# Gate bias as an identity product, cross-attention weights asked for later, expert numbers read a tile ahead

**Profiler page.** One profiled execution on the slowest core, in us unless ns is written; L12 is line 12 of the kernel. 1 busy time (PEld: TensorE's weight loads), 2 busy tenths in 40 slices (PEclk: granted clock), 3 DMA queues, 4 the chain that ended last, 5 costly groups with the idle time before them and its releaser, 6 DMA issues.

```text
span 454.6 us, 10886 instructions
## 1 busy us (share of the span) xinstructions
PE 413.6 (91%) x3844; PEld 330.4 (73%) x3844; DVE 353.4 (78%) x810; ACT 247.0 (54%) x707; POOL 131.8 (29%) x246
## 2 busy tenths in 40 slices
PE   3899899999799999999999999999999899799992
PEld 2667667786677869678687877867869689687861
DVE  5889999777896997798699799889876565146774
ACT  3255577676463645555475464654554344265662
POOL 6165224204313122232122133033021110345442
PEclk9999999999699999999999999999999999989997
DMA  6943525845243102113011122121100200222221
GB/s 189 293 166 123 169 93 167 261 154 183 82 141 94 48 25 71 52 44 94 2 48 59 48 71 64 32 82 45 39 13 13 71 18 8 71 69 60 70 81 58
DMA packets 27602, 39.44 MB, mean 87 GB/s; under 512 B 4000, under 2 KB 21664, under 8 KB 27552
## 3 DMA queue, kind: packets, MB, share of 16 engines
q1 hardware_dynamic: 24416, 28.24, 19.7%
q0 software_dynamic: 3136, 10.52, 7.5%
HBM read 25.12 MB, written 13.63 MB: 85 GB/s over the span
## 4 chain that ended last, share of the span: by engine, by line
PE 71%; DVE 17%; ACT 4%; issue 4%; DMA 2%; POOL 1%; SPq 1%; POOLq 0%; DVEq 0%; ACTq 0%
PE b_ps L1680 7%; PE xyz L1524 7%; PE xyz L1567 6%; PE xyz L1553 5%; PE b_ps L1432 4%; PE b_ps L1433 4%; PE b_ps L1434 4%; PE b_ps L1683 3%; DVE mx L1167 3%; DVE E L1169 3%; PE xyz L1432 2%; PE xyz L1782 2%; PE xyz L1784 2%; PE xyz L1434 2%; PE xyz L1433 2%
## 5 line engine op out<-in xcount | busy, mean ns | idle before, releaser
L1167 DVE TENSOR_REDUCE mx<-xyz 128x8 f32<-128x512 f32 x64 | 43.7, 682 | 6.3 <-PE xyz L1524 6.0
L1169 DVE TENSOR_TENSOR E<-xyz,mx 128x512 f32<-128x512 f32 x64 | 44.2, 691 | 2.2
L1524 PE MATMUL xyz<-kT,qT 32*64 32x128 f32 (+1 forms) x768 | 41.1, 320 | 4.2 <-ACT qT L834 1.6
L876 ACT ACTIVATE th<-b_ps,mrh 128x256 f32<-128x256 f32 (+1 forms) x45 | 20.1, 448 | 36.2 <-PE b_ps L1683 34.8
L1553 PE MATMUL xyz<-cst,E 128*128 128x128 f32 x256 | 35.4, 277 | 3.8 <-ACT E L807 1.8
L1680 PE MATMUL b_ps<-w_gu_hi,ms_hi 128*128 (+2 forms) x90 | 37.1, 413 | 0.4 <-DVE hid L1253 0.3
L1553 PEld LDWEIGHTS xyz<-cst,E 128*128 128x128 f32 x256 | 29.0, 140 | 10.3 <-ACT E L840 3.9
L1567 PEld LDWEIGHTS xyz<-vb,kT 128*64 128x64 f32 x1024 | 32.7, 140 | 4.6 <-issue 3.7
L1524 PEld LDWEIGHTS xyz<-kT,qT 32*64 32x64 f32 x768 | 20.1, 130 | 21.2 <-PE xyz L1524 10.9
L1567 PE MATMUL xyz<-vb,kT 128*64 128x18 f32 (+1 forms) x1024 | 35.0, 220 | 0.5 <-DVE kT L1219 0.2
L1680 PE MATMUL b_ps<-w_gu_lo,ms_hi 128*128 (+2 forms) x90 | 33.4, 371 | 0.0
(11 more groups left out here) (347 smaller groups left out, 1199.4 us busy)
## 6 DMA issues: line engine op xcount, KB each, us to landing
qkv_rows<-qrow SPq DMA_DIRECT2D x13, 384.0 KB, 2.6
xm<-h_rows SPq DMA_DIRECT2D x17, 128.0 KB, 2.1
h_rows<-xm SPq DMA_DIRECT2D x17, 128.0 KB, 2.0
x_sb<-in_x_dram SPq DMA_DIRECT2D x8, 256.0 KB, 2.8
out_dram<-over_gu_lo SPq DMA_DIRECT2D x16, 128.0 KB, 1.7
xq<-x_rows SPq DMA_DIRECT2D x13, 128.0 KB, 2.8
over_gu_hi<-in_x_dram SPq DMA_DIRECT2D x3, 512.0 KB, 7.6
ctxT_a<-in_ctxT_dram SPq DMA_DIRECT2D x8, 128.0 KB, 2.9
```

Source lines behind the costliest of these rows:

```text
L876: act.activation(th[i % 2][:, 0:w], m_banks(m)[j % 2][:, 0:w], ACT.Tanh, scale=mrh[:, m % 2:m % 2 + 1]).then_inc(S["th_ready"], 1)
L1167: dve.tensor_reduce(mx[:, t, heads], s, AX.X, ALU.max).then_inc(max_ready, 1)
L1169: dve.tensor_tensor(E[t][:, b * 512:(b + 1) * 512].rearrange("p (h k) -> p h k", k=SEQ), s, mx[:, t, heads].unsqueeze(2).to_broadcast([P, ...
L1524: last = pe.matmul(xy[t][q, hp, o:o + w], qT[t][rows, c, q], kT[t][rows, (2 * c + b) * w:(2 * c + b + 1) * w], start=not masked, stop=True ...
```

**Starting point.**

| what | value |
|---|---|
| time, median of 3 runs (lowest to highest) | 457.08 us (456.4 to 460.51) |
| profiled execution: its own time, span | 456.76 us, 454.6 us |
| busy over the span: TensorE (PE), VectorE (DVE), ScalarE (ACT), GpSimd (POOL) | 413.6, 353.4, 247.0, 131.8 us |
| chain that ended last, shares: PE, DVE, ACT, issue | 71%, 17%, 4%, 4% |
| 0 to 10 us: PE, DVE busy; DMA share | 2.71, 4.95 us; 0.62 |
| 10 to 20 us: the same | 7.15, 8.67 us; 0.88 |
| 30 to 40, 40 to 50, 50 to 60, 60 to 70 us: DVE busy | 9.56, 9.46, 9.55, 9.83 us |
| 400 to 410, 410 to 420, 420 to 430, 430 to 440 us: PE busy | 10.00 us each |
| 440 to 455 us: PE, DVE busy | 5.79, 8.50 us |

**Task.**

```python
vm = expert_mask(token_type_ids)[..., None]
x = rms_norm(hidden_states, ln_in_w)
mixed = jnp.where(vm, x @ v_qkv, x @ l_qkv)
# q, k, v with rotary positions, causal attention in 16 heads
hidden_states = residual + jnp.where(vm, ctx @ v_dense, ctx @ l_dense)
# cross-attention to encoder_outputs through cq_w, ckv_w, cdense_w
mi = rms_norm(hidden_states, ln_post_attn_w)
v_out = silu(mi @ v_gate) * (mi @ v_up) @ v_down
l_out = silu(mi @ l_gate) * (mi @ l_up) @ l_down
hidden_states = hidden_states + jnp.where(vm, v_out, l_out)
# second layer
memory_proj = einsum('bme,de->bmd', memory, W_mem)
attn = softmax(einsum('bnd,bmd->bnm', hidden_states, memory_proj) / sqrt(D))
memory_context = einsum('bnm,bmd->bnd', attn, memory_proj)
gate = sigmoid(einsum('bnf,df->bnd', concat([hidden_states, memory_context]), W_gate) + b_gate)
fused = hidden_states + gate * memory_context
return rmsnorm(fused, norm_w)
```

**Modification.** The bias of the last layer's gate is added by VectorE into a buffer in tiles 0 to 9 as before; in tiles 10 to 15 TensorE multiplies the identity with the broadcast bias into the same bank, and ScalarE takes the tanh straight from the bank. `load_wb` (the second layer's weights) moves from the SyncE list of `W0` to `W1`, `load_wa` (the cross-attention weights) behind the first four split weights, and `load_x:0` from `W1` to the end of `W0`. The lists of `W0` are reordered on all engines. The expert number of a tile is read after the transposes of the tile before (`q_T`) and after the first gate-up products of the slot before (`gu0`).

```diff
+BIAS_PE = 10
...
             ("W0", dict(
                 sp="""
-                    load_types:0 load_ln:0 q_in:0 load_rk:0 q_in:1 load_w:0 load_id:0 load_wa:0 load_w:1 load_w:2
-                    load_w:3 load_zero:0 load_xs:1 load_w:4 q_in:2 load_w:5 load_w:7 q_in:3 load_ca:0 load_wb:0
-                    load_cst:0 load_xs:2 load_xs:3 q_in:4 load_w:6 q_in:5 q_in:6 q_in:7""",
+                    load_types:0 load_rk:0 load_ln:0 q_in:0 load_id:0 q_in:1 q_in:2 load_w:0 load_w:1 load_w:2
+                    load_w:3 load_wa:0 load_zero:0 load_cst:0 load_xs:1 load_xs:2 load_w:4 load_xs:3 load_w:5
+                    load_ca:0 q_in:3 q_in:4 q_in:5 q_in:6 load_w:7 load_w:6 q_in:7 load_x:0""",
...
                 dve="""
-                    route_t:0 pos:0 rank:0 wsplit:0 q_T:0 rank2:0 table:0 wsplit:1 wsplit:2 wsplit:3 q_out:0 q_T:1
...
+                    route_t:0 pos:0 rank:0 table:0 rank2:0 q_T:0 wsplit:0 wsplit:1 wsplit:2 wsplit:3 q_T:1 rank3:0
...
                 pe="""
-                    rank:0 q_T:0 q_T:1 table:0 q_v:0 q_qk:0 q_qk:1 q_v:1 q_v:2 q_qk:2 q_T:2 q_qk:3 q_v:3 q_qk:4 q_v:4
-                    qkT:0 qkT:1 score_a:0 score:0 score_a:1 q_v:5 score:1 q_qk:5 probT:0 probT:1 q_T:3 pv:0 q_v:6 pv:1
...
+                    q_T:0 rank:0 table:0 q_T:1 q_qk:0 q_T:2 q_v:0 q_v:1 q_qk:1 q_qk:2 q_v:2 q_qk:3 q_v:3 q_qk:4 qkT:0
+                    score_a:0 score:0 qkT:1 score_a:1 q_v:4 score:1 probT:0 q_qk:5 q_v:5 probT:1 q_T:3 pv:0 q_qk:6
...
             ("W1", dict(
                 sp="""
-                    load_x:0 load_w:9 q_st:8 load_w:8 q_in:8 q_in:9 q_st:9 q_st:10 load_ca:2 q_st:11 load_w:10
+                    load_w:9 q_in:8 q_st:8 load_w:8 q_in:9 load_wb:0 q_st:9 q_st:10 load_ca:2 q_st:11 load_w:10
...
(in L1, VectorE's list loses gate:10 to gate:15)
...
             def gate(n, t):                                  # ScalarE
                 u, turn = late_set(n, t)
-                act.wait_ge(S["zb_ready"], tl(n, t))
-                act.activation(z[u], z[u], ACT.Tanh, scale=0.5).then_inc(S["tz_ready"], 1)
+                if index(n, t) < BIAS_PE:
+                    act.wait_ge(S["zb_ready"], tl(n, t))
+                    act.activation(z[u], z[u], ACT.Tanh, scale=0.5).then_inc(S["tz_ready"], 1)
+                else:
+                    act.wait_ge(S["gate_ps"], tl(n, t))
+                    act.activation(z[u], L[u][:, H:2 * H], ACT.Tanh, scale=0.5).then_inc(S["tz_ready"], 1)
...
+            def q_load(s):
+                q_expert[q_first(s)] = pe.value_load(expert_q[0:1, s:s + 1], min_val=0, max_val=1)
+
+            def m_load(m):
+                expert[m] = pe.value_load(expert_i[0:1, m:m + 1], min_val=0, max_val=1) if m < N_TILES else 1
+
             def q_T(n, t):
...
                 if k == 0:
                     pe.wait_ge(S["rank_step"], RANK_EXPERT)
-                if 0 <= k < N_SORT:
-                    q_expert[q_first(s)] = pe.value_load(expert_q[0:1, s:s + 1], min_val=0, max_val=1)
+                    q_load(s)
...
                 last.then_inc(S["qT_ps"], 1)
+                if 0 <= k < N_SORT - 1:
+                    q_load(s + 1)
...
             def miT(n, t):
                 if m == 0:
...
-                expert[m] = pe.value_load(expert_i[0:1, m:m + 1], min_val=0, max_val=1) if m < N_TILES else 1
+                    m_load(m)
...
             def gu(j):
...
                     last.then_inc(S["gu_ps"], 1)
+                    if j == 0 and m < N_SLOT - 1:
+                        m_load(m + 1)
...
             def gate(n, t):                                  # TensorE
                 pe.matmul(L[u], mcT[u], w_memT[:, :], start=True, stop=False, skip_group_check=True)
+                if index(n, t) >= BIAS_PE:
+                    pe.wait_ge(S["ld_wb"], 16 * 6)
+                    pe.matmul(L[u][:, H:2 * H], ident, b_gate[:, :], start=False, stop=False, skip_group_check=True)
                 for c in range(HC):
                     last = pe.matmul(L[u][:, H:2 * H], h3T[u][:, c, :], w_gate[:, c, :], start=False, stop=(c == HC - 1), skip_group_check=True)
```

More of the change, by code:

```diff
@@ L383, in xattn_kernel @@
                 sp="""
-                    load_types:0 load_ln:0 q_in:0 load_rk:0 q_in:1 load_w:0 load_id:0 load_wa:0 load_w:1 load_w:2
-                    load_w:3 load_zero:0 load_xs:1 load_w:4 q_in:2 load_w:5 load_w:7 q_in:3 load_ca:0 load_wb:0
-                    load_cst:0 load_xs:2 load_xs:3 q_in:4 load_w:6 q_in:5 q_in:6 q_in:7""",
+                    load_types:0 load_rk:0 load_ln:0 q_in:0 load_id:0 q_in:1 q_in:2 load_w:0 load_w:1 load_w:2
+                    load_w:3 load_wa:0 load_zero:0 load_cst:0 load_xs:1 load_xs:2 load_w:4 load_xs:3 load_w:5
+                    load_ca:0 q_in:3 q_in:4 q_in:5 q_in:6 load_w:7 load_w:6 q_in:7 load_x:0""",
                 act="""
-                    q_sq:0 q_sq:1 q_T:0 wsplit:0 wsplit:1 q_T:1 wsplit:2 wsplit:3 q_out:0 q_T:2 q_out:2 q_sq:2 q_sq:3
-                    wsplit:4 rope:0 qkT:0 qkT:1 q_out:4 score:0 wsplit:5 probT:0 score:1 probT:1 q_T:3 rope:1 q_out:6
+                    q_T:0 wsplit:0 q_sq:0 wsplit:1 q_T:1 wsplit:2 wsplit:3 q_out:0 q_sq:1 q_T:2 q_out:2 rope:0 q_sq:2
+                    qkT:0 wsplit:4 wsplit:5 qkT:1 q_out:4 score:0 probT:0 score:1 q_T:3 probT:1 q_sq:3 rope:1 q_out:6
                     ctxT:0 q_sq:4 q_T:4 ctxT:1 q_out:8 q_T:5 q_sq:5 wsplit:6 q_sq:6 h1T:0 h1T:1 dense:0 dense:1
@@ L393, in xattn_kernel @@
                 dve="""
-                    route_t:0 pos:0 rank:0 wsplit:0 q_T:0 rank2:0 table:0 wsplit:1 wsplit:2 wsplit:3 q_out:0 q_T:1
-                    rank3:0 q_out:1 q_out:2 rope:0 q_T:2 q_out:3 rope:1 masks:0 qkT:0 qkT:1 q_out:4 score:0 score:1
-                    q_out:5 probT:0 probT:1 q_T:3 rank4:0 pv:0 wsplit:4 q_out:6 ctxT:0 pv:1 q_out:7 wsplit:5 q_T:4
+                    route_t:0 pos:0 rank:0 table:0 rank2:0 q_T:0 wsplit:0 wsplit:1 wsplit:2 wsplit:3 q_T:1 rank3:0
+                    q_out:0 q_T:2 q_out:1 q_out:2 rope:0 q_out:3 masks:0 qkT:0 rope:1 wsplit:4 qkT:1 score:0 q_out:4
+                    score:1 q_out:5 probT:0 probT:1 q_T:3 wsplit:5 pv:0 rank4:0 q_out:6 ctxT:0 q_out:7 pv:1 q_T:4
                     ctxT:1 q_out:8 rank5:0 q_T:5 dense:0 dense:1 q_out:9 rank6:0 q_T:6 cscore:0 q_out:10 cscore:1
@@ L400, in xattn_kernel @@
                 pool="""
-                    q_sq:0 q_sq:1 x_sort:4 x_sort:5 rope:0 x_sort:6 rope:1 q_sq:2 x_sort:7 x_sort:8 x_sort:9 x_sort:10
+                    q_sq:0 q_sq:1 x_sort:4 x_sort:5 rope:0 x_sort:6 x_sort:7 rope:1 q_sq:2 x_sort:8 x_sort:9 x_sort:10
                     x_sort:11 x_sort:12 x_sort:13 x_sort:14 x_sort:15 q_sq:3 q_sq:4 q_sq:5 dense:0 q_sq:6 dense:1""",
                 pe="""
-                    rank:0 q_T:0 q_T:1 table:0 q_v:0 q_qk:0 q_qk:1 q_v:1 q_v:2 q_qk:2 q_T:2 q_qk:3 q_v:3 q_qk:4 q_v:4
-                    qkT:0 qkT:1 score_a:0 score:0 score_a:1 q_v:5 score:1 q_qk:5 probT:0 probT:1 q_T:3 pv:0 q_v:6 pv:1
-                    q_qk:6 ctxT:0 q_qk:7 q_v:7 q_T:4 ctxT:1 q_v:8 q_qk:8 q_T:5 dense:0 dense:1 q_v:9 h1T:0 h1T:1
+                    q_T:0 rank:0 table:0 q_T:1 q_qk:0 q_T:2 q_v:0 q_v:1 q_qk:1 q_qk:2 q_v:2 q_qk:3 q_v:3 q_qk:4 qkT:0
+                    score_a:0 score:0 qkT:1 score_a:1 q_v:4 score:1 probT:0 q_qk:5 q_v:5 probT:1 q_T:3 pv:0 q_qk:6
+                    pv:1 ctxT:0 q_v:6 q_qk:7 q_v:7 q_T:4 ctxT:1 q_v:8 q_qk:8 q_T:5 dense:0 dense:1 q_v:9 h1T:0 h1T:1
                     cproj:0 cproj:1 q_T:6 cscore_a:0 cscore_a:1 cscore:0 cscore:1 q_v:10 q_qk:9 cprobT:0 q_T:7 q_qk:10
@@ L589, in xattn_kernel @@
                     mscore:11 fin:1 attnT:10 gate:7 fuse:7 mscore:12 mscore:13 attnT:11 fin:2 fin:3 mscore:14 attnT:12
-                    attnT:13 gate:8 fin:4 fuse:8 mscore:15 attnT:14 attnT:15 gate:9 gate:10 fin:5 fin:6 fuse:9 gate:11
-                    fin:7 fuse:10 fuse:11 fin:8 fin:9 fin:10 gate:12 gate:13 fin:11 fuse:12 gate:14 fuse:13 gate:15
-                    fuse:14 fuse:15 fin:12 fin:13 fin:14 fin:15""",
+                    attnT:13 gate:8 fin:4 fuse:8 mscore:15 attnT:14 attnT:15 gate:9 fin:5 fin:6 fuse:9 fin:7 fuse:10
+                    fuse:11 fin:8 fin:9 fin:10 fin:11 fuse:12 fuse:13 fuse:14 fuse:15 fin:12 fin:13 fin:14 fin:15""",
                 pool="""
```

**Forecast.** The prediction took TensorE to set the end in the last 50 us, and VectorE the chain up to about 66 us. It summed 457.1 + 2.1 - 2.5 - 0.8 = about 455.9 us and predicted 455.7 us, range 451.5 to 460.0.

**After the run.** The edit cost 0.94% of the run time.

| what | before | after |
|---|---|---|
| time, median | 456.74 us | 461.93 us (461.43 to 462.23, 4 runs) |
| ratio to the kernel before, 95% interval | 1 | 1.0094 (1.0060 to 1.0128) |
| profiled execution: its own time, span | 456.76 us, 454.6 us | 461.71 us, 459.6 us |
| busy: PE, DVE, ACT, POOL | 413.6, 353.4, 247.0, 131.8 us | 416.3, 353.1, 245.7, 131.1 us |

The kernel is slower by about 0.9% of 457 us, some 4.3 us, and lies outside the range that was given. (The two medians are 5.2 us apart; this text goes by the ratio, here and in the experiments.)

A forecast was written before the change was run, and what follows sets the result against it.

The forecast's parts named there:

- the tail: Last 50 us, set by TensorE: six identity products add 2.6 us, VectorE's last addition saves 0.4, costing about 2.1 us.
- the start: Kernel start: second split weight, awaited 2.2 us by TensorE, is asked for earlier; 0.8 us gained despite more ranking before splits.
- The reads: Expert numbers read earlier in TensorE's stream: 2.5 us gained of 7.2 us idle before both helpers' transposes.
- 5.4 us at 11 places and 1.8 us at 6: Idle time no releaser explains, before the transposes of both helpers; 2.5 us of the 7.2 counted as gain.
- mostly covered: In TensorE's stream: queued transposes or first gate-up products should mostly hide the expert-number reads placed behind them.
- The way to a slower kernel: Reads stay exposed, start order delays first products about 2.5 us, plus the tail's 2.1: 461.7 us; slower by over 1%: 0.12.

**Why the prediction was wrong.**

It forecast 455.7 us, no change to slightly faster, and the kernel took 461.93 us. It summed +2.1 us for the tail, -2.5 us for reading the expert numbers earlier and -0.8 us for the start (from 457.1 us that makes 455.9). The main cause of the slowdown is two costs of nearly the same size, both in TensorE's stream: the six identity products (put alone into the kernel before: ratio 1.0041, +1.9 us) and the reads of the qkv tiles' expert numbers, now behind the transposes of the tile before (alone: ratio 1.0042, +1.9 us). With these reads put back to their old place the changed kernel took 459.48 us, ratio 1.0062 in place of 1.0094. The reordered start adds about 1.1 us (alone: 1.0023, from 1.0001 to 1.0044), and the reads for the MLP slots nothing that can be measured (alone: 1.0001).

**The tail was right.** The prediction took TensorE for the limit there and VectorE for the one that follows. So it is: each identity product costs TensorE 0.43 us, six cost 2.6 us, and of VectorE's six additions only what stands behind TensorE's last product counts. What comes off the end was put at 0.4 us and measured 0.8 us: 3.8 us from TensorE's last product to the last VectorE instruction before, 3.0 us after. By the trace that is +1.8 us, for a forecast +2.1.

**The reads were wrong, and this is the step that failed.** The prediction took 5.4 us at 11 places and 1.8 us at 6 for idle time of TensorE that moving the reads would give back in part. The rows that it read put TensorE's weight loads and matmuls together. For the transposes of the qkv tiles (`q_T`) all of the 5.4 us stood on the weight-load row. The matmul row of the kernel before, at the same line (what ended its idle time, us, times), has no such idle time:

```profile
  DVE qrow L1119: 1.1, 3
  DMA cst<-in_consts_dram: 0.9, 1
  DVE qkv L1133: 0.8, 1
```

Before the transposes of the MLP slots (`miT`, L1656) the matmul row held 0.5 us of the 1.8:

```profile
  issue: 0.5, 2
```

While the weight-load row waited, earlier matmuls still ran, and no time was lost: there was close to nothing to gain. Nor did most of that idle time hang on where the reads stand. With them moved behind six products the weight-load row shows before these transposes (with them behind the transposes of the tile before it is 4.5 us at 7 places):

```profile
  issue: 4.3, 8
```

With the reads behind six products, where they are covered, the ratio is 1.0001, for the qkv tiles and for the MLP slots alike.

The other half of the step is what the reads then cost. They were expected to be "mostly covered" behind queued transposes. Two transposes occupy TensorE for about 0.2 to 0.4 us, and behind them it stood still for another 0.39 and 0.65 us, on the chain, and a third time for 0.3 us. At the old place the products of the tile before ran meanwhile. The Trainium skill, "Advanced Engine Details and Errata", section "Sequencer Loop", says that the sequencer executes control instructions itself, and that other engine instructions can be read and queued while it does. If a register read is taken for such an instruction, the work behind it would be queued during the read; the standstills of 0.39 and 0.65 us differ, and for this read they decide.

**The start was wrong in its sign, and its cause is open.** A gain of 0.8 us was forecast because the second split weight is asked for earlier. TensorE's longest wait for a split weight went from 2.2 to 4.9 us, since VectorE ranks before it splits the first weight, and the first product now starts at 12.77 us (10.61 us before). That cost nothing that can be read at 50 us: there the traces of the kernels with one part each lie from 0.4 us ahead to 0.4 us behind the kernel before, and the one with the new lists is 0.4 us ahead. The lists alone cost 0.23% with an interval that just leaves out zero. A good part of it goes with TensorE's clock: in their trace 1.4 us are lost between 69 and 77 us, where 0.57 of the clock was granted from 70 to 74 us, while the changed kernel, with the same lists and a clock of 1.00 there, loses 1.3 us, as much as the qkv reads alone. Their ten timed runs had a mean clock of 0.975 to 0.984, those of the kernel before 0.979 to 0.992. Why the clock was lower, and which of the moved loads or list entries does it, was not settled.

The way to a slower kernel that the prediction named, reads exposed at their new places and first products later by about 2.5 us, 461.7 us, was given 0.12. It came near in its parts: the qkv reads were exposed, and the first product started 2.2 us later. But that it met the time is partly luck: the later first product cost nothing that can be read at 50 us, and where it put 2.5 us stand 1.9 us of the reads, to which it gave no price of their own, and about 1.1 us of the lists, a good part of which goes with the clock.

**What to carry to other kernels.**

Before counting idle time as a gain, read TensorE's matmul row alone: idle time of the weight-load row under running matmuls was worth nothing here. A register read in TensorE's stream belongs behind more queued work than it lasts; here six products covered it and two short transposes did not. Work moved from an engine that follows to the engine that sets the end is paid in full at the end, less only what the follower adds behind the last product (here 2.6 us, less 0.8 us).

**What the runs showed of the hardware that was not expected.**

Between the MLP and the last layer TensorE waits for transfers, and what clock it is granted afterwards differs from one profiled execution to the next. Stretches of the kernel after, then of the one with the identity products alone (us, busy time of PE, PEld, DVE, ACT and POOL with counts, granted clock of TensorE as a share of full speed, DMA share, GB/s):

```profile
396.00:400.00 4.00, 1.50 (x6) 1.04 (x7) 0.00 (x0) 0.95 (x3) 2.86 (x3) 0.69 0.31 98
400.00:404.00 4.00, 4.00 (x19) 3.52 (x20) 0.94 (x4) 2.28 (x9) 2.75 (x3) 0.50 0.35 98
```

```profile
396.00:400.00 4.00, 2.77 (x22) 2.15 (x21) 0.94 (x4) 2.87 (x9) 3.09 (x4) 1.00 0.35 106
400.00:404.00 4.00, 4.00 (x28) 3.31 (x28) 2.16 (x10) 2.53 (x11) 3.00 (x4) 1.00 0.40 115
```

The kernel before was granted 0.73 and 0.84 in these two stretches, at the lower of the two levels (1.2 of 2.4 GHz) for part of them. Its trace and the after trace part here by 1.0 us more (from 2.2 us late at the last MLP result to 3.2 us), while the kernel with the identity products alone, granted 1.00, went from 0.3 us late to 0.8 us early. So the 1.0 us of the two traces is not shown to be the change's; a single pair of traces is uncertain by about that much at this place, and only the timed ratios decide. The lower level also stands between 116 and 129 us in every one of these traces, for differing lengths, and from 70 to 76 us in the two kernels that have the new lists and read the qkv tiles' numbers at the old place. The mean clock of a whole run goes with its time: of 29 runs of the kernel before, nine at 0.979 took 458.58 us in the median, twelve at 0.986 457.07 us, and three at 0.992 456.19 us. The Trainium skill, "TensorE: Matmul & The Clock Gate", Part 1 on the clock gate, says that the clock falls to its half after idleness and that the moment of the switch varies because the chip's observation does not start with the kernel. The first agrees with the kernel before, where TensorE was busy 1.67 us of the 4 us from 392 us and the clock then fell. That the switch varies agrees too: with 1.75 us busy in the same stretch the kernel with the identity products alone kept 1.00. What it varies with is shown by no run here.
